# Adding four experts' shares pairwise on two engines, and moving the inner norm, products and casts by some slots

## What was changed

The products of shares and gates are stored with the expert as the outermost axis. GpSimd adds the first two experts' products to the last two at slot 30, and VectorE adds the two halves at slot 32; before, VectorE reduced over the innermost axis at slot 31. The first inner norm starts at slot 36 instead of 35, and its product with the reciprocal deviation stands ten slots behind instead of nine. The subtraction of the rounded projections stands four slots behind the projection instead of two, the casts nine instead of eight. The product of the weighted sums with the mask of padding stands at slot 29 instead of 27, and the transposition and the first small layer at 51 and 54 instead of 50 and 52.

```diff
--- before.py
+++ after.py
@@ -159,7 +159,7 @@
 KDIM = PARTS * D
 MROWS = 3
 
-MASK_LAG, OT_AT, SEL_AT = 1, 27, 35
+MASK_LAG, OT_AT, SEL_AT = 1, 29, 35
 
 
 
@@ -268,7 +268,7 @@
         OT = sb("OT", [P, PADDED])
         RAW = sb("RAW", [P, HEADS, TILES, SELC])
         GL = sb("GL", [P, HEADS * TILES, EXPERTS, EXPERTS + 1])
-        MIXP = sb("MIXP", [P, HEADS * TILES, D, EXPERTS])
+        MIXP = sb("MIXP", [P, EXPERTS, HEADS * TILES, D])
         Y = sb("Y", [P, HEADS * TILES, D])
         YC = sb("YC", [P, HEADS * TILES, D])
         FX = sb("FX", [P, TILES, HEADS, D])
@@ -378,14 +378,14 @@
             return isinstance(it, int) and it == 1
 
         PROJ_HALF = (2, 0, 1)
-        OUT_LAG, NORM_LAG = 0, 9
+        OUT_LAG, Y_LAG, Z_LAG = 0, 10, 9
         A_AT = (2, 3, 5, 6, 9, 10)
-        RELU_LAG, REST_LAG, CAST_LAG = 0, 2, 8
+        RELU_LAG, REST_LAG, CAST_LAG = 0, 4, 9
 
         PROJ_AT = (22, 31, 38, 45, 65, 74)
         V_AT, TURN_AT, RESID_AT = (3, 7), (16, 19), 20
-        DEN_AT, MIX_AT, Y_AT = 17, 31, 35
-        FX_AT, FC1_AT, FC2_AT, Z_AT = 50, 52, 60, 63
+        DEN_AT, MIX_AT, Y_AT = 17, 32, 36
+        FX_AT, FC1_AT, FC2_AT, Z_AT = 51, 54, 60, 63
         FO_AT, FG_AT = 77, 82
         MAX0_AT, MAX1_AT = 67, 9
         SPLIT0_AT, SPLIT1_AT = 50, 6
@@ -590,10 +590,15 @@
 
                                 done(pool, "mix_w", b + 1)
                                 k6 = slice(n * TILES, (n + 1) * TILES)
-                                pool.tensor_tensor(MIXP[:, k6, :, :].rearrange("p k d e -> p k e d"),
+                                pool.tensor_tensor(MIXP[:, :, k6, :].rearrange("p e k d -> p k e d"),
                                                    RAW[:, n, :, 0:RAWC].rearrange("p t (e c) -> p t e c", e=EXPERTS)[:, :, :, 0:D],
                                                    W4[:, k6, :].rearrange("p k (e o) -> p k e o", o=1).broadcast_to((P, TILES, EXPERTS, D)),
                                                    ALU.mult).then_inc(S("mixed"), 1)
+                        if slot == DEN_AT + 9 + HEADS:
+                            pool.wait_ge(S("mixed"), HEADS * (b + 1))
+                            pool.tensor_tensor(MIXP[:, 0:2, :, :].rearrange("p e k d -> p (e k d)"),
+                                               MIXP[:, 0:2, :, :].rearrange("p e k d -> p (e k d)"),
+                                               MIXP[:, 2:4, :, :].rearrange("p e k d -> p (e k d)"), ALU.add).then_inc(S("mix_halved"), 1)
                         for name, at, v in (("y", Y_AT + 4, 6), ("z", Z_AT + 4, 12)):
                             if slot == at and it_static(b) != BATCH - 1:
                                 done(pool, f"{name}_var", b + 1)
@@ -876,7 +881,7 @@
                     stage(dve.tensor_tensor(OT[:, 0:SEQ], PS[:, PV_BANK:PV_BANK + 2, :].rearrange("p a w -> p (a w)")[:, 0:SEQ],
                                             MT[q][:, n, :], ALU.mult), "ot")
 
-                def inner_norm(name, b, slot, at, src, v, gain, bias, dst):
+                def inner_norm(name, b, slot, at, lag, src, v, gain, bias, dst):
 
                     k24 = HEADS * TILES
                     s1 = lambda x: S1[:, x, :].rearrange("p (k o) -> p k o", o=1).broadcast_to((P, k24, D))
@@ -889,7 +894,7 @@
                     if slot == at + 3:
                         dve.wait_ge(S(f"{name}_squared"), b + 1)
                         stage(dve.reduce_sum(S1[:, v - 1, :], AS[:, :, :].rearrange("p t (n d) -> p (t n) d", n=HEADS), AX.X), f"{name}_var")
-                    if slot == at + NORM_LAG:
+                    if slot == at + lag:
                         if it_static(b) == BATCH - 1:
                             dve.wait_ge(S("last_std"), 1 if name == "y" else 2)
                             dve.reciprocal(S1[:, v + 1, :], S1[:, v, :]).then_inc(S("last_rstd"), 1)
@@ -897,10 +902,10 @@
                         else:
                             dve.wait_ge(S(f"{name}_rstd"), b + 1)
                         stage(dve.tensor_tensor(YC[:, :, :], YC[:, :, :], s1(v + 1), ALU.mult), f"{name}_norm")
-                    if slot == at + NORM_LAG + 1:
+                    if slot == at + lag + 1:
                         done(dve, f"{name}_norm", b + 1)
                         stage(dve.tensor_tensor(YC[:, :, :], YC[:, :, :], gain[:, 0:1, :].broadcast_to((P, k24, D)), ALU.mult), f"{name}_gain")
-                    if slot == at + NORM_LAG + 2:
+                    if slot == at + lag + 2:
                         done(dve, f"{name}_gain", b + 1)
                         stage(dve.tensor_tensor(dst, YC[:, :, :] if name == "z" else YC[:, :, :].rearrange("p (n t) d -> p n t d", n=HEADS),
                                                 bias[:, 0:1, :].broadcast_to((P, k24, D)) if name == "z" else
@@ -982,13 +987,13 @@
                             done(dve, "gate_den", b + 1)
                             stage(dve.tensor_tensor(W4, W4, bc4(19), ALU.mult), "mix_w")
                         if slot == MIX_AT:
-                            dve.wait_ge(S("mixed"), HEADS * (b + 1))
-                            stage(dve.reduce_sum(Y[:, :, :], MIXP[:, :, :, :], AX.X), "mixture")
+                            dve.wait_ge(S("mix_halved"), b + 1)
+                            stage(dve.tensor_tensor(Y[:, :, :], MIXP[:, 0, :, :], MIXP[:, 1, :, :], ALU.add), "mixture")
                         if slot == MIX_AT + 1:
                             done(dve, "mixture", b + 1)
                             dve.wait_ge(S("resid"), HEADS)
                             stage(dve.tensor_tensor(Y[:, :, :], Y[:, :, :], R[:, :, :, :].rearrange("p n t d -> p (n t) d"), ALU.add), "y_in")
-                        inner_norm("y", b, slot, Y_AT, Y[:, :, :], 6, LNG, LNB, FX[:, :, :, :].rearrange("p t n d -> p n t d"))
+                        inner_norm("y", b, slot, Y_AT, Y_LAG, Y[:, :, :], 6, LNG, LNB, FX[:, :, :, :].rearrange("p t n d -> p n t d"))
                         if slot == FC1_AT + RELU_LAG + 1:
                             dve.wait_ge(S("fc1_relu"), b + 1)
                             stage(dve.scalar_tensor_tensor(HXT[:, :], FXT[:, :], 0.0, HXT[:, :], ALU.not_equal, ALU.mult), "hxt")
@@ -999,7 +1004,7 @@
                         if slot == FC2_AT + 2:
                             done(dve, "fc2", b + 1)
                             stage(dve.tensor_tensor(Y[:, :, :], Y[:, :, :], FX[:, :, :, :].rearrange("p t n d -> p (t n) d"), ALU.add), "z_in")
-                        inner_norm("z", b, slot, Z_AT, Y[:, :, :], 12, FNG, FNB, FO[:, :, :, :].rearrange("p t n d -> p (t n) d"))
+                        inner_norm("z", b, slot, Z_AT, Z_LAG, Y[:, :, :], 12, FNG, FNB, FO[:, :, :, :].rearrange("p t n d -> p (t n) d"))
                         bf = lambda x: S1[:, x, 0:TILES].rearrange("p (t o) -> p t o", o=1).broadcast_to((P, TILES, HEADS))
                         if slot == FG_AT + 1:
                             dve.wait_ge(S("fg_psum"), b + 1)
```

## The computation

```python
# h: (16, 708, 64) tokens, after a patch embedding and a linear attention; 4 heads, 4 experts, D = 16
scores = jnp.einsum('bnesd,bntd->bnest', q, k) * d ** 0.5 + causal
att = jax.nn.softmax(scores, axis=-1)
qkv = jnp.einsum('bnest,bntd->bnesd', att, v)
qkv = jnp.where(pad[:, :, None], 0.0, qkv)
out = jnp.transpose(qkv, (0, 1, 3, 2, 4)).reshape(b, nh, s, ne * d)
gs = jax.nn.softmax(jnp.einsum('bnsf,nef->bnse', out, gate_w) + gate_b[None, :, None, :], axis=-1)
mixed = jnp.einsum('bnsed,bnse->bnsd', out.reshape(b, nh, s, ne, d), gs)   # sum over the 4 experts
hn = layernorm(mixed + resid, ln_g, ln_b)                                  # the first inner norm, "y"
fx = jnp.transpose(hn, (0, 2, 1, 3)).reshape(b, s, nh, d)
hx = jax.nn.relu(fx @ fc1_w.T + fc1_b)                                     # zero where fx == 0
hx = layernorm(hx @ fc2_w.T + fc2_b + fx, fnorm_g, fnorm_b)                # the second inner norm, "z"
```

## Baseline

| what | value |
|---|---|
| time, median of 3 runs | 1467.92 us |
| profiled execution: its time, its span | 1465.51 us, 1463.3 us |
| granted TensorE clock, mean over the span | 0.973 |
| busy: TensorE matmul, VectorE | 1329.3 us (91%), 1204.2 us (82%) |
| busy: ScalarE, GpSimd | 928.3 us (63%), 742.8 us (51%) |
| chain that ended last: TensorE, VectorE, ScalarE, issue, GpSimd | 68%, 18%, 6%, 5%, 2% |
| GpSimd's masks, L521 | x384, mean 676 ns |
| VectorE's reduction over the experts, L986 | x16, 28.0 us |

### Its profile

How to read it: one execution, slowest core, us unless ns; L and a number is a source line. 1 busy time by engine, 2 the same in 40 slices (tenths; PEclk the granted TensorE clock), 3 DMA queues, 4 the chain that set the end, 5 groups by cost and what they waited for, 6 DMA issues and landing times.

```text
span 1463.3 us, 32157 instructions
## 1 busy us (share of the span) xinstructions
PE 1329.3 (91%) x12106; PEld 788.0 (54%) x12170; DVE 1204.2 (82%) x2378; ACT 928.3 (63%) x2028; POOL 742.8 (51%) x964
## 2 busy tenths in 40 slices
PE   5998589999999999999999999999999999999781
PEld 3887335555555555555555555555555555555341
DVE  6775698788989898989899898989898989888334
ACT  2454137766766767767676767676776766766761
POOL 4453223355555646464646555656555555634541
PEclk8999799999999999999999999999999999999995
DMA  6200661503333333333333324141423333330000
GB/s 237 98 34 9 71 74 20 65 9 45 44 39 50 40 49 40 50 39 50 40 50 38 51 28 57 17 58 19 59 30 45 45 39 50 40 49 3 7 6 5
DMA packets 59633, 65.83 MB, mean 45 GB/s; under 512 B 20312, under 2 KB 58200, under 8 KB 58456
## 3 DMA queue, kind: packets, MB, share of 16 engines
q1 hardware_dynamic: 59048, 62.59, 29.1%
q10 hardware_dynamic: 432, 1.20, 0.2%
HBM read 13.38 MB, written 2.90 MB: 11 GB/s over the span
## 4 chain that ended last, share of the span: by engine, by line
PE 68%; DVE 18%; ACT 6%; issue 5%; POOL 2%; DMA 1%; SPq 0%; ACTq 0%; POOLq 0%; DVEq 0%
PE PS L1230 17%; PE PS L1192 15%; PE PS L1207 13%; DVE NM L862 9%; PE PS L1242 4%; PE PS L1210 4%; ACT PT L671 3%; PE PS L1320 2%; PE PS L1328 2%; PE PS L1373 1%; DVE NP L862 1%; DVE S L885 1%; DVE YC L888 1%; PE PS L1350 1%; DVE OT L876 1%
## 5 line engine op out<-in xcount | busy, mean ns | idle before, releaser
L671 ACT ACTIVATE PT<-PS 128x392 f32<-128x392 f32 (+3 forms) x1408 | 685.1, 523 | 239.9 <-PE PS L1192 231.7
L862 DVE TENSOR_REDUCE NM<-PS 128x1 f32<-128x452 f32 (+4 forms) x1216 | 677.4, 586 | 84.1 <-PE PS L1210 44.6
L1207 PE MATMUL PS<-KA,QA 125*128 125x452 bf16 (+5 forms) x2048 | 487.5, 290 | 38.1 <-DVE NM L862 15.1
L1192 PE MATMUL PS<-QA,KA 128*128 128x392 bf16 (+3 forms) x1344 | 459.8, 345 | 39.1 <-ACT PT L671 38.3
L521 POOL TENSOR_SCALAR_AFFINE_SELECT PT<-PT 128x512 f32<-128x512 f32 (+1 forms) x384 | 255.7, 676 | 251.0 <-ACT PT L671 248.4
L1230 PE MATMUL PS<-PT,VA 128*32 128x196 f32 (+4 forms) x5120 | 306.2, 366 | 0.6 <-POOL PT L521 0.6
L1207 PEld LDWEIGHTS PS<-KA,QA 125*128 125x128 bf16 (+1 forms) x2048 | 186.8, 100 | 151.2 <-DVE NM L862 57.3
L1192 PEld LDWEIGHTS PS<-QA,KA 128*128 128x128 bf16 (+1 forms) x1408 | 142.6, 102 | 217.4 <-ACT PT L671 121.1
L1210 PE MATMUL PS<-MASKB,IDB 128*128 128x128 bf16 (+3 forms) x896 | 225.9, 252 | 0.0
L1230 PEld LDWEIGHTS PS<-PT,VA 128*32 128x32 f32 x5120 | 137.7, 109 | 148.9 <-issue 119.7
L862 DVE TENSOR_REDUCE NP<-PS 128x2 f32<-128x392 f32 (+1 forms) x192 | 112.5, 601 | 30.6 <-PE PS L1210 29.3
(11 more groups left out here) (210 smaller groups left out, 1448.3 us busy)
## 6 DMA issues: line engine op xcount, KB each, us to landing
QA<-Q SPq DMA_DIRECT2D x192, 177.0 KB, 6.4
X<-in_x SPq DMA_DIRECT2D x8, 1176.0 KB, 7.5
KA<-K SPq DMA_DIRECT2D x128, 44.2 KB, 6.8
KA<-K2B SPq DMA_DIRECT2D x64, 44.2 KB, 6.9
MT<-MK SPq DMA_DIRECT2D x64, 44.2 KB, 4.3
out<-OUT SPq DMA_DIRECT2D x16, 160.0 KB
H<-in_txt SPq DMA_DIRECT2D x8, 256.0 KB, 7.5
QA<-NT SPq DMA_DIRECT2D x32, 33.2 KB
```

The costliest lines, as they stand in the source:

```text
L671: act.activation(PT[j][0:r, e0:e0 + ne, lo - j * P:lo - j * P + w], PS[0:r, ring_bank(S_BANKS, p, slot), 0:ne * w].rearrange("p (e w) -> p ...
L862: dve.tensor_reduce(dst, PS[0:r, ring_bank(M_BANKS, 1 - p, slot), 0:ne * w].rearrange("p (e w) -> p e w", e=ne), AX.X, ALU.max, negate=Tru ...
L1192: pe.matmul(PS[0:r, ring_bank(S_BANKS, p, slot), 0:ne * w], KA[p][:, n, j * P:j * P + r], QA[p][:, h0:h0 + ne, lo:lo + w], start=True, sto ...
L1207: mm = pe.matmul(bank[:, e * w:(e + 1) * w], QA[q][0:P - MROWS, n * EXPERTS + e0 + e, s0:s0 + r], KA[q][0:P - MROWS, n, lo:lo + w], start= ...
```

## Forecast, written ahead of the run

VectorE was taken to set the pace where the change acts; 0.8 to 0.9 us of ScalarE's wait would go, part come back at the masks, leaving 0.5 us in each of sixteen iterations, 8 us: 1460 us, range 1449 to 1470.

## Timing with the edit

The edit cost 0.90% of the run time.

The changed kernel took 1478.86 us (median of four runs, 1478.7 to 1479.42) beside 1466.87 us for the kernel before on the same chip: a ratio of 1.0090 with a 95% interval of 1.0078 to 1.0103. By the medians it is 12 us slower, by the ratio 13 us. The profiled execution took 1478.95 us, its span is 1476.9 us.

A forecast was written before the change was run, and what follows sets the result against it.

The forecast's parts named there:

- a lighter mixture: At the mixture over experts: VectorE's 1.75 us reduction becomes a 0.55 us addition, 1.2 us less each time, some 19 us.
- VectorE would wait about 1.1 us for GpSimd's addition: At slot 32: VectorE arrives at about 772.2 us, GpSimd's 1.84 us addition ends at about 773.4 us.
- The net gain at that point: At slot 32: after VectorE's wait for GpSimd, 0.5 us of the 1.2 us saved was claimed to remain.
- a margin of a third of a microsecond: GpSimd's power ends at 785.05 us, masks behind it; TensorE begins sums needing the first mask at 785.41 us.
- The later products, rests and casts: Instructions moved to later slots: claimed to remove VectorE waits that TensorE does not feel; no gain counted.
- The strongest way to the other side: GpSimd's addition and later power delay masks 0.8 us more than TensorE gains: about 1474 us; slower by over 0.2%: chance 0.16.

## Review

### Why the prediction was wrong

The main cause of the outcome is the move of the first small layer from slot 52 to slot 54, which the prediction never priced. Slot 54 also holds sixteen matmuls of the weighted sums, 1.40 us on TensorE. TensorE runs in order, so the layer starts only behind them. ScalarE, in order too, waits 2.57 us for it (38.8 us over the loop, 6.3 us before) and takes the next exponential late. And TensorE loses the layer's 0.9 us there, where before it ran the layer in time that it would have spent waiting anyway: in the kernel before, the sums start 47.40 us behind ScalarE's exponential of slot 0 with the layer ahead of them, and 47.39 us without it. The move alone, in the kernel before, made it 1.08% slower (15.6 us). The changed kernel with the layer at slot 53, ahead of the sums, takes 0.9968 of the kernel before instead of 1.0090. Those two runs are what shows it.

Point by point, against the prediction of 1460 us, which took 0.5 us as gained in each of sixteen iterations:

- VectorE sets the pace around the mixture, and a lighter mixture helps: right. VectorE lost 16.7 us of work where 19 us were expected. ScalarE's wait for the centring fell from 1.77 to 0.67 us, TensorE's wait behind it from 1.12 to 0.18 us, and at slot 47 the loop was 1.02 us ahead, where 0.8 to 0.9 us were expected.
- VectorE would wait about 1.1 us for GpSimd's addition: wrong. It waited in two iterations of sixteen (7.6 us in all), as the addition ended at 778.06 us in the iteration read and VectorE came to it at 778.37 us. Counted from ScalarE's exponential of slot 29, GpSimd ended at 3.5 us where the forecast took 4.0 (it began the four products 0.9 us sooner), and VectorE came at 3.8 us where the forecast took 2.8, with the subtraction of the rounded projections and the product of the sums now standing later in its order. The addition without the other moves shows the wait: 2.7 us in the iteration read, a little over half of it because a cast stood ahead of the addition, and a kernel 2.0% slower.
- The net gain at that point, 0.5 us: the forecast's own numbers do not give it. A wait of 1.1 us against 1.2 us less work leaves 0.1 us. That 0.8 to 0.9 us came near the measured lead was in part luck: the wait that did not come made up for the slip.
- The masks behind the power of 4.2 us take part of the gain back, with a margin of a third of a microsecond: right in mechanism, but the margin was used the wrong way round. It is not what is lost but the most that TensorE can keep, less what the power itself moves back. The power ended 41.03 us behind the exponential of slot 0 instead of 40.71 us, so of the margin of 0.36 us almost nothing was left. TensorE waited 0.65 us for the mask at slot 47, and of the lead of 1.02 us there was 0.12 us at slot 48, where the forecast kept 0.5 us.
- The later products, rests and casts "take away waits of VectorE that TensorE does not feel": this is the step that failed, for what it left out. It looked only at what the moves take away, not at what each moved instruction meets in its new slot, and the small layer's move stands nowhere in the sum. The product of the sums was no loss (put back alone, the ratio was 1.0094 beside 1.0090), but the layer was: 0.94 us an iteration between slots 53 and 54.
- The strongest way to the other side named the masks, with 1474 us. The slower outcome came, but not that way: the masks cost 0.90 us an iteration, which the lead of 1.02 us pays; the layer is what carried it over.

So the masks explain why the gain did not come, and the layer why a loss did. With the layer at slot 53 the iteration is as long as in the kernel before (76.67 and 76.69 us in the profiled executions). The times of that run, 1465.88 beside 1470.61 us, are 4.7 us better; the traces show no such gain in the loop, and where it comes from stays open. Whether moving the norm back by a slot, with the cast kept behind the addition, would win the 0.9 us at slot 48 was not tried: the run for it also moved the cast ahead of the addition and was 2.3% slower.

On the addition, the Trainium skill's "GPSIMD Engine Reference", section "Elementwise — side-by-side cycle accounting", gives 4497 ns for an addition of 2048 fp32 elements on GpSimd. By that alone one of 768 elements would take an estimated 1.7 us; the trace has 1.82 us, so it agrees to within a tenth.

### What to carry to other kernels

When engines run in order and the work is hung on slots, look at what else stands in the new slot of every moved instruction on its own engine, and at which engine waits for its result before it goes on with the main work. An instruction that stood where its engine waited anyway was free there and costs its full time elsewhere: here one slot of one layer was worth 1.2% of the kernel by the measured times, and 0.94 us of an iteration of 77 us by the traces. When something becomes earlier and then meets a wait, the margin ahead of that wait is the most that can be kept. Undo a change of many parts one part at a time, and before each run write down what the edit moves past what: the runs with the norm put back and with the addition alone measured in large part the order of a cast and an addition, not what they were meant to.

### What the runs showed of the hardware

VectorE's addition of two operands of 384 elements took from 559 to 966 ns, by what GpSimd did at the time. In the kernel with the addition alone it took 961 to 966 ns in the fifteen iterations in which GpSimd ran masks beside it, and 559 ns in the last, with GpSimd idle. In the changed kernel, with GpSimd at a cast, it took 655 to 669 ns in thirteen iterations. The group of instructions in the kernel with the addition alone:

```profile
L991 DVE TENSOR_TENSOR Y<-MIXP x16: 559/964/966, 313.0 to 1472.2; 128x384 f32<-128x384 f32 x16
```

and what GpSimd ran when that addition started at 791.45 us:

```profile
791.36 1.54 POOL L521 TENSOR_SCALAR_AFFINE_SELECT PT<-PT 128x512 f32<-128x512 f32 x2
```

The Trainium skill's "SBUF — State Buffer", section "Who interferes with whom", says that a VectorE instruction with two inputs in SBUF contends with a GpSimd instruction that reads SBUF. The durations agree; that this port and nothing else is the cause was not isolated here. The reduction that the change took out has one input. It took 1743 to 1755 ns in all sixteen iterations, thirteen of them with GpSimd at a cast for most of the time and the last with GpSimd idle.
